# Attention products in pairs of 64 rows, with three score buffers

**Profiler page.** How to read it: one execution, slowest core, us unless ns; L and a number is a source line. 1 busy time by engine, 2 the same in 40 slices (tenths; PEclk the granted TensorE clock), 3 DMA queues, 4 the chain that set the end, 5 groups by cost and what they waited for, 6 DMA issues and landing times. The chain is left out here.

```text
span 792.5 us, 17816 instructions
## 1 busy us (share of the span) xinstructions
PE 680.4 (86%) x6797; PEld 485.5 (61%) x6797; DVE 617.2 (78%) x1179; ACT 528.4 (67%) x840; POOL 309.7 (39%) x500
## 2 busy tenths in 40 slices
PE   4988869999999999774999699999999998905882
PEld 2666545667766767653666547767667666705672
DVE  4899966888888788896987648788877878982883
ACT  3377878777777777373677787777777773722552
POOL 2246663333333335306433333333333344061775
PEclk9689978999999999995998889999999998955997
DMA  7910008999999988114000079999999991024461
GB/s 242 253 43 1 1 1 157 168 169 173 170 169 170 173 161 148 54 54 141 21 2 1 1 133 167 173 169 172 169 167 174 170 164 56 1 81 134 146 188 43
DMA packets 58120, 94.74 MB, mean 120 GB/s; under 512 B 7088, under 2 KB 23730, under 8 KB 57780
## 3 DMA queue, kind: packets, MB, share of 16 engines
q0 software_dynamic: 39168, 73.47, 48.4%
q1 hardware_dynamic: 18020, 18.03, 8.2%
q10 hardware_dynamic: 848, 2.10, 0.7%
HBM read 14.82 MB, written 14.79 MB: 37 GB/s over the span
## 5 line engine op out<-in xcount | busy, mean ns | idle before, releaser
L1240 PE MATMUL banks<-q_T,k_T 128*128 128x512 f16 x1024 | 264.6, 385 | 2.4 <-ACT nm L573 1.5
L890 DVE TENSOR_TENSOR e_l<-e_f,e_h 128x1024 f16<-128x1024 f32 x172 | 211.3, 1246 | 52.2 <-DMA e_h<-e_f 49.8
L584 ACT ACTIVATE e_f<-banks,nbias,c_ 128x1024 f32<-128x1024 f32 x172 | 206.6, 1204 | 60.6 <-PE banks L1240 57.5
L1254 PE MATMUL banks<-v_mm,e_l 128*128 128x65 f16 x2048 | 206.9, 194 | 0.0
L1254 PEld LDWEIGHTS banks<-v_mm,e_l 128*128 128x128 f16 x2048 | 182.3, 98 | 26.7
L390 POOL DMA_DIRECT2D e_h<-e_f x166 | 88.3, 532 | 174.2 <-ACT e_f L584 161.4
L1254 PE MATMUL banks<-v_mm,e_h 128*128 128x129 f16 x1376 | 143.3, 222 | 4.5 <-DVE e_l L890 4.3
L1254 PEld LDWEIGHTS banks<-v_mm,e_h 128*128 128x128 f16 x1376 | 124.3, 98 | 25.0 <-DVE e_l L890 7.0
L1240 PEld LDWEIGHTS banks<-q_T,k_T 128*128 128x128 f16 x1024 | 84.6, 98 | 75.0 <-issue 5.0
L584 ACT ACTIVATE x_all<-banks,nbias,c_ 128x1024 f32<-128x1024 f32 x84 | 101.1, 1204 | 29.5 <-PE banks L1240 27.3
L890 DVE TENSOR_TENSOR e_l<-x_all,e_x 128x1024 f16<-128x1024 f32 x84 | 103.6, 1243 | 19.3 <-DMA e_x<-x_all 14.8
(11 more groups left out here) (260 smaller groups left out, 1150.9 us busy)
## 6 DMA issues: line engine op xcount, KB each, us to landing
e_h<-e_f POOLq DMA_DIRECT2D x166, 256.0 KB, 3.8
e_x<-x_all POOLq DMA_DIRECT2D x82, 256.0 KB, 3.8
x_all<-x SPq DMA_DIRECT2D x12, 512.0 KB, 4.3
rows_d<-e_x SPq DMA_DIRECT2D x1, 5180.0 KB, 25.6
k_T<-rows_d SPq DMA_DIRECT2D x20, 259.0 KB, 3.2
attn<-weT ACTq DMA_DIRECT2D x1, 2048.0 KB, 7.9
q_T<-wqkvT SPq DMA_DIRECT2D x1, 768.0 KB, 6.4
out<-k_T POOLq DMA_INDIRECT x40, 2.5
```

The source lines that it names most:

```text
L584: act.activation(whole[s % NEF], ps_S[s % 2], ACT.Exp, bias=bias_of(h), scale=CESC).then_inc(s_E, 1)
L890: dve.tensor_tensor(low[s % NLO], whole[s % NEF], high[s % NHI], ALU.subtract).then_inc(s_El, 1)
L1240: ins = pe.matmul(ps_S[k % 2][:, c * BANK:(c + 1) * BANK], kt, q_T[:, h * N + at:h * N + at + BANK], start=(a == 0), stop=(a == 1), skip_g ...
L1254: ins = pe.matmul(ps_O[:, q // 2, q % 2, 0:w], e[:, q * P:(q + 1) * P], v_mm[:, at, 0:w], start=(j == 0 and q % 2 == 0 and w == VW), stop= ...
```

**Starting point.**

| | before |
|---|---|
| median of 3 runs | 791.05 us |
| profiled execution: its own time | 794.32 us |
| profiled execution: span | 792.5 us |
| TensorE matmul, busy | 680.4 us (86%) |
| VectorE, busy | 617.2 us (78%) |
| ScalarE, busy | 528.4 us (67%) |
| GpSimd, busy | 309.7 us (39%) |

**Task.**

```python
def attention(x):                      # x: (2, 2048, 256)
    xn = layernorm(x, ln_gamma, ln_beta)
    q, k, v = (heads(xn @ w.T) for w in (w_q, w_k, w_v))      # (2, 4, 2048, 64)
    qn = rmsnorm(q, q_gamma) * 64 ** -0.5
    kn = rmsnorm(k, k_gamma)
    attn = softmax(einsum('bhid,bhjd->bhij', qn, kn))
    out = einsum('bhij,bhjd->bhid', attn, v)
    return merge(out) @ w_o.T + b_o

x = x + layernorm(attention(layernorm(x)))
chosen = argmax(x @ gate_w.T)
x = x + layernorm(x + (x @ expert_w[chosen].T))
```

**Change tried.**

- Scores: the product of the low parts of q and k is left out; the other three products run over 64 partitions each, the upper and the lower half side by side on different banks. `q_T` is stored with high and low swapped for every second bank of queries.
- Values: each product of 128 keys becomes two over 64 keys, and the upper and lower halves run side by side on different query tiles. The low value half adds into the same 65 columns as the high one, so the output needs two banks and not four, and a third score buffer takes the two that come free.
- The pairs are kept apart by waits on TensorE's own semaphores (`s_half`, `s_outer`, `s_PV`).
- VectorE multiplies the outputs by the inverse sums when it moves them out, two steps into the next block; GpSimd's pass at the end of the batch and the halves' sum are gone. The factor `CIV` moves into the output weights.
- ScalarE casts every eighth step, which the DMA cast before.

```diff
-    ps_S = [bank(0, 2), bank(2, 2)]
-    ps_O = bank(4, 4).rearrange("p (b c) -> p b c", c=BANK)[:, :, 0:2 * VS].rearrange(
-        "p b (q c) -> p b q c", c=VS)[:, :, :, 0:VW]
+    ps_S = [bank(2 * i, 2) for i in range(3)]
+    ps_O = bank(6, 2).rearrange("p (b c) -> p b c", c=BANK)[:, :, 0:QT // 2 * (DH + 1)].rearrange(
+        "p b (q c) -> p b q c", c=DH + 1)
...
     def act_casts(s):
-        return s % ALL == ALL - 3
+        return s % ALL == ALL - 3 or s % 8 == 7 and s % ALL < ALL - END
...
     # VectorE, move_out
-    dve.reciprocal(sums.rearrange("p (b q) -> p b q", q=2), ps_O[:, :, :, DH]).then_inc(s_Oev, 1)
-    for i in range(2):
-        at = local * QT + i * QT // 2
-        dve.tensor_reduce(attn[:, at:at + QT // 2, :].rearrange("p (b q) c -> p b q c", q=2),
-                          ps_OV[:, 2 * i:2 * i + 2, :, :, :], AX.X, ALU.add).then_inc(s_Oev, 1)
+    dve.reciprocal(inverse, ps_O[:, :, :, DH]).then_inc(s_rl, 1)
+    dve.wait_ge(s_rl, unit + 1)
+    for i in range(2):
+        at = qb * QT + i * QT // 2
+        dve.tensor_tensor(attn[:, at:at + QT // 2, h, :], ps_O[:, i, :, 0:DH], spread(inverse[:, i, :], 2, DH), ALU.mult).then_inc(s_Oev, 1)
...
     # TensorE, one step
+    UP, DOWN = slice(0, DH), slice(DH, P)
+
+    def score_product(s, rows, a, c, start, stop):
+        h, qb, j = s // STEPS % H, s % STEPS // NT, s % NT
+        at = h * N + qb * QB + c * BANK
+        return pe.matmul(ps_S[s % ALL % 3][:, c * BANK:(c + 1) * BANK], k_T[rows, a, h * N + j * P:h * N + (j + 1) * P],
+                         q_T[rows, at:at + BANK], start=start, stop=stop, skip_group_check=True)
+
+    def value_products(s, rows, q):
+        j = s % NT
+        first = rows == (UP, DOWN)[q // (QT // 2)] and q % (QT // 2) == 0
+        v = v_mm[rows, j * H + s // STEPS % H, :]
+        o = ps_O[:, q // (QT // 2), q % (QT // 2), :]
+        at = slice(q * P, (q + 1) * P)
+        return ((o, high[s % NHI][rows, at], v[:, 0:DH + 1], first and j == 0),
+                (o[:, 0:DH], high[s % NHI][rows, at], v[:, DH + 1:VW], False),
+                (o, low[s % NLO][rows, at], v[:, 0:DH + 1], False))
+
+    def side_by_side(up, down):
+        for u, d in zip(up, down):
+            for out, l, r, start in (u, d):
+                ins = pe.matmul(out, l, r, start=start, stop=False, skip_group_check=True)
+        return ins
+
+    def step(s):
+        i = s - LAG
+        unit = i // NT
+        pe.wait_ge(s_E, s - 2)
+        score_product(s, UP, 0, 0, True, False)
+        score_product(s, DOWN, 1, 1, True, False)
+        score_product(s, UP, 1, 0, False, False)
+        score_product(s, DOWN, 0, 1, False, False).then_inc(s_half, 1)
+        pe.wait_ge(s_El, i + 1)
...
+        if i > 0:
+            pe.wait_ge(s_PV, i)
+        for q in range(QT // 2):
+            ins = side_by_side(value_products(i, UP, q), value_products(i, DOWN, q + QT // 2))
+        ins.then_inc(s_outer, 1)
+        done = s // ALL * (ALL - LAG) + s % ALL - LAG + 1
+        pe.wait_ge(s_half, done)
+        score_product(s, UP, 0, 1, False, True)
+        score_product(s, DOWN, 1, 0, False, True).then_inc(s_S, 1)
+        pe.wait_ge(s_outer, done)
+        for q in range(QT // 2):
+            ins = side_by_side(value_products(i, UP, q + QT // 2), value_products(i, DOWN, q))
+        ins.then_inc(s_PV, 1)
```

More of the change, by code:

```diff
@@ L24, in build @@
     LAG = 6
+    OUT = 2
     NEF, NHI, NLO = 6, 6, 4
@@ L58, in build @@
         v_mm = sb("v_mm", [P, NT * H, VS], f16)
-        attn = sb("attn", [P, H * NQB * QT, DH], f32)
+        attn = sb("attn", [P, NT, H, DH], f32)
         e_f = sb("e_f", [P, 4, QB], f32)
@@ L85, in build @@
         k32 = k_T[:, :, :].rearrange("p a n -> p (a n)").bitcast(f32)
-        q32 = q_T[:, :].bitcast(f32)
-        xa = [q32[:, i * 2 * D:(i + 1) * 2 * D].rearrange("p (t d) -> p t d", d=D) for i in range(NP)]
+        heads_out = attn[:, :, :, :].rearrange("p t h d -> p t (h d)")
         x1_all = k32[:, 0:NT * RW].rearrange("p (t d) -> p t d", d=RW)
@@ L126, in build @@
         nbias = sb("nbias", [P, H], f32)
-        rl = sb("rl", [P, H * NT], f32)
+        rl = sb("rl", [P, 2, QT], f32)
         e_f2 = e_f32[:, 2 * QB:]
@@ L162, in bank @@
             return banks[:, i * BANK:(i + n) * BANK]
-        ps_S = [bank(0, 2), bank(2, 2)]
-        ps_O = bank(4, 4).rearrange("p (b c) -> p b c", c=BANK)[:, :, 0:2 * VS].rearrange(
-            "p b (q c) -> p b q c", c=VS)[:, :, :, 0:VW]
-        ps_OV = bank(4, 4).rearrange("p (b c) -> p b c", c=BANK)[:, :, 0:2 * VS].rearrange(
-            "p b (q s c) -> p b q c s", q=2, s=2)[:, :, :, 0:DH, :]
+        ps_S = [bank(2 * i, 2) for i in range(3)]
+        ps_O = bank(6, 2).rearrange("p (b c) -> p b c", c=BANK)[:, :, 0:QT // 2 * (DH + 1)].rearrange(
+            "p b (q c) -> p b q c", c=DH + 1)
         ps_T = bank(0, 2).rearrange("p (k c) -> p k c", k=KH)
@@ L187, in build @@
         ps_gm = bank(5)[:, 0:NE]
-        raw_we = attn[:, :, :].rearrange("p t d -> p (t d)").rearrange("p (k n) -> p k n", k=KH)
+        raw_we = attn[:, :, :, :].rearrange("p t h d -> p (t h d)").rearrange("p (k n) -> p k n", k=KH)
         raw_q = q_T[:, :].bitcast(f32)
@@ L205, in build @@
         s_o = [sem(f"s_o{i}") for i in range(NOT)]
+        s_half, s_outer = sems("half outer")
         s_cast = [sem(f"s_cast{i}") for i in range(NHI)]
         s_id, s_ones, s_wf, s_qg, s_q2 = sems("id ones wf qg q2")
-        s_at, s_xr, s_tid, s_wI, s_wr, s_wl2 = sems("at xr tid wI wr wl2")
+        s_xr, s_tid, s_wI, s_wr, s_wl2 = sems("xr tid wI wr wl2")
         s_prep, s_const, s_ws, s_woc, s_wgc, s_bc, s_wm, s_b2, s_bq, s_wl = sems("prep const ws woc wgc bc wm b2 bq wl")
@@ L241, in spread, with swapped @@
             return ap.to_broadcast(shape)
+        def swapped(at):
+            return at * P // BANK % 2
         def groups(body):
@@ L390, in _ @@
                         pool.dma_start(high[s % NHI], whole[s % NEF]).then_inc(s_cast[s % NHI], 16)
[L392 to L395, removed]
                 def name_tokens(gi):
@@ L408, in scatter @@
                                                 in_=x1_all[:, i, :], in_offset=None).then_inc(s_sc, 16)
[L410 to L420, removed]
+                pool.wait_ge(s_S, (b + 1) * ALL)
                 for gi in range(NG):
@@ L511, in high_qk @@
                         act.wait_ge(s_T2, n - 1)
-                    act.activation(qs[:, :, 0:DH], qn.rearrange("p (h d) -> p h d", d=DH), ACT.Copy).then_inc(s_hi, 1)
-                    act.activation(qs[:, H:, 2 * DH:], qn[:, D:].rearrange("p (h d) -> p h d", d=DH), ACT.Copy).then_inc(s_hi, 1)
+                    for first, at in ((0, 2 * DH), (H, 0)) if swapped(n % NT) else ((0, 0), (H, 2 * DH)):
+                        act.activation(qs[:, first:, at:at + DH], qn[:, first * DH:].rearrange("p (h d) -> p h d", d=DH), ACT.Copy).then_inc(s_hi, 1)
                 def move_q(n, at):
@@ L583, in exp_step @@
                         act.wait_ge(s_El, s - NEF + 1)
-                    act.activation(whole[s % NEF], ps_S[s % 2], ACT.Exp, bias=bias_of(h), scale=CESC).then_inc(s_E, 1)
+                    act.activation(whole[s % NEF], ps_S[s % ALL % 3], ACT.Exp, bias=bias_of(h), scale=CESC).then_inc(s_E, 1)
                     j = s - 1
@@ L589, in exp_step @@
                         act.wait_ge(s_E, j + 1)
-                        if j < NHI:
-                            act.wait_ge(s_init, 16)
                         act.activation(high[j % NHI], whole[j % NEF], ACT.Copy).then_inc(s_EhA, 1)
@@ L741, in centre_output_weights @@
                 dve.wait_ge(s_woc, 1)
-                dve.tensor_scalar(wosum[:, :], wosum[:, :], 1.0 / D, None, ALU.mult).then_inc(s_woc, 1)
+                dve.scalar_tensor_tensor(out=wosum[:, :], in0=wosum[:, :], scalar=1.0 / D, in1=CIV.to_broadcast([P, KH]),
+                                         op0=ALU.mult, op1=ALU.mult).then_inc(s_woc, 1)
                 dve.wait_ge(s_woc, 2)
-                dve.tensor_tensor(raw_wo, raw_wo, spread(wosum[:, :], 2, D), ALU.subtract).then_inc(s_woc, 1)
+                dve.scalar_tensor_tensor(out=raw_wo, in0=raw_wo, scalar=CIV, in1=spread(wosum[:, :], 2, D),
+                                         op0=ALU.mult, op1=ALU.subtract).then_inc(s_woc, 1)
                 dve.tensor_reduce(bsum[:, :], bo_row[:, :], AX.X, ALU.add).then_inc(s_bc, 1)
@@ L812, in low_qk @@
                     qs = qk_s[t % 2]
+                    hi = 2 * DH * swapped(at)
                     dve.tensor_tensor(qs[:, :, DH:2 * DH], qk_n[t % 2].rearrange("p (h d) -> p h d", d=DH),
-                                      qs[:, :, 0:DH], ALU.subtract).then_inc(s_lo, 1)
+                                      qs[:, :, hi:hi + DH], ALU.subtract).then_inc(s_lo, 1)
                     dve.wait_ge(s_q2, n + 1)
@@ L890, in parts, with move_out @@
                     dve.tensor_tensor(low[s % NLO], whole[s % NEF], high[s % NHI], ALU.subtract).then_inc(s_El, 1)
```

(77 more changed lines are left out.)

**Effect.** The edit cost 8.0% of the run time.

The changed kernel takes 854.3 us (median of 10 runs) against 790.7 us (median of 10): the ratio is 1.080, with a 95% interval of 1.078 to 1.083. It is slower by 64 us. One of the ten runs, 915.1 us at a granted clock of 0.64 instead of 0.93, is left out of the ratio.

What follows compares the result with a forecast made beforehand. The prediction took TensorE to set the pace in the steady attention: 0.13 us less in each of 244 steps, 32 us, and 1 us less for GpSimd's normalising, gave 760 us, with a range of 742 to 798 us.

Steps and rivals of the forecast that it cites:

- what TensorE costs while it runs: TensorE's steady attention step: scores plus values, 1.36 to 1.42 us against 1.55 us before.
- 0.65 us for the scores: Score products of a step: three quarters of 0.86 us, if two products over 64 rows really run at the same time.
- 0.71 to 0.77 us for the values: Value products of a step: 0.65 us for columns plus a surcharge of 0.06 or 0.12 us for 48 products.
- I take 1.42 us: 0.13 us less in each of 244 changed steps: Steady attention: a step of 1.42 us, allowing for jitter and short gaps, saves 32 us in all.
- The surcharge of three times the products: Value products: 2.4 ns each above their columns, 0.06 us a step if once a pair, 0.12 us if on each.
- The strongest way to the other side: Value products overlap only in part: values 1.03 us, a step 1.68 us, about 823 us; slower overall had chance 0.24.
- The other engines: Steady attention, nearly as full as TensorE: ScalarE 1.36 us a step, VectorE 1.31, DMA engines about 1.25.
- The moving out of the outputs: VectorE's work in the steady attention: adds 0.09 us a step to VectorE, but stays off the path.
- The end of a batch: GpSimd's normalising, which the change removes, lies mostly beside other work: 1 us less in all.

**Why the prediction was wrong.**

The forecast was 760 us, by a step of 1.42 us instead of 1.55; measured were 854.3 us against 790.7.

**The main cause: TensorE's instructions do not arrive fast enough.** The change raises them from 40 to 108 a step (20 and 54 products, each with its weight load). They come in blocks of 256, one DMA packet of 16 KB each. At the running pace a block is used up in 3.3 us, but one arrived every 4.4 us, so TensorE stood still once in nearly every block, mostly 127 products apart, for 0.1 to 2.1 us, even in the middle of a run of products. Of 28 such gaps in 500 to 640 us, 27 end 1.2 to 1.6 us after a packet of the instruction queue has landed. A step takes 1.81 us on average and 1.40 us while it runs, and these gaps are most of the 0.41 us between: 13.1 us in 210 to 300 us is 0.26 us a step, and the first products behind a gap are slower as well. A wait for the moving out of the outputs adds 0.04 us, and late casts a little.

Three experiments show it. With three value products made two (the low value half then stays beside the high one and is not added), so 76 instructions a step, and pairs, own waits and casts unchanged, the kernel took 775.3 us, 79 us less than with 108, and the waits for instructions in 210 to 300 us fell from 13.1 to at most 1.2 us. With the kernel before left as it was but its columns cut into 56 products a step instead of 20, the same gaps appeared and it took 845.5 us instead of 790.5; a little less than half of these 55 us are gaps, the rest is a running step of 1.67 us instead of 1.55. With the value products over 128 rows, 60 instructions a step, TensorE had no gaps for instructions at all.

The Trainium skill, page "Runtime: NRT & Kernel Launch", section "Instruction fetch mechanics", says that an engine's instructions are refilled in blocks of 16 KiB, which are 256 instructions. The trace agrees: 0.52 MB in 32 packets, and gaps 127 products with their weight loads apart. The same section calls the cost of crossing such a boundary mostly hidden. That holds for the kernel before, where a block lasts 10 us; in the changed kernel the measurement decides, and the gaps at these boundaries cost most of 0.41 us a step.

**Right: what TensorE costs while it runs.** For a step of TensorE the prediction had 0.65 us for the scores, three quarters of 0.86, if the halves run at the same time; the chain shows 0.43 + 0.22 us. It had 0.71 to 0.77 us for the values; measured is 0.76 us. A step of 1.42 us was expected, and 1.40 us is what runs between the gaps.

**The step that failed** is the one from that sum to the time: "I take 1.42 us: 0.13 us less in each of 244 changed steps". The surcharge of three times the products was looked for in the products (2.4 ns each) and not in the supply of their instructions, which had no term in the sum: a block arrived each 4.4 us where 3.3 us were needed. The row to ask was the instruction queue of the page before: 55 packets for 13594 matmuls and weight loads, 10 us for a block in the attention. Times 40 / 108 and times 1.40 / 1.55 this gives 3.3 us for a block. No row of before shows that 3.3 us is too short, but it shows that a supply is asked for three times its rate, and that is a risk with a price. Instead of 0.13 us less, a step became 0.27 us longer (1.81 against 1.54 us on average), and the two attention stretches 68 us longer together.

**The strongest way to the other side had the right sign and the wrong mechanism.** As the main risk the prediction named that the 48 value products overlap only in part, a step of 1.68 us and 823 us. That would have cost 1.03 us; the 48 products take 0.76 us, so it is not overlap that fails.

**The other engines.** ScalarE, VectorE and the DMA engines were expected nearly full, at 1.25 to 1.36 us a step. As TensorE was late, they never got there: they are busy 71%, 69% and 73% of the window 500 to 640 us. With 76 instructions a step they do limit now and then: the step runs in 1.36 us but averages 1.49, as casts come in that land only after 4.5 us.

**The moving out of the outputs was said to stay off the path, and that was wrong too.** At the first value product of each block of 1024 queries, once in 16 steps, TensorE waits for it. In the changed kernel it waits 0.71 us, for instance until 244.44 us, which is 0.10 us after VectorE's multiplication ends; with 76 instructions a step it waits 1.3 us. The kernel before shows no such wait of TensorE in 210 to 300 or 500 to 640 us. It is 0.04 us a step in the changed kernel, so even without the gaps for instructions 1.42 us was somewhat too good.

**The end of a batch** was right to be left small: outside the two attention stretches the profiled run is shorter by 13 us (384.4 against 397.8 us), but the kernel before with its columns cut smaller, which is unchanged there, is shorter by 8 us as well (389.9 us), so no more than a few of these are the change's.

**What to carry to other kernels.**

Count the instructions of the busiest engine per microsecond before and after, not only the columns or the bytes: here TensorE ran freely with 256 instructions per 10 us, nearly so when it would use them in 4.6 us, and stood still when it wanted them in 3.8 or 3.3 us, though each product was as fast as hoped. A halved or cut product is a second instruction and a second weight load; if two narrow products share their stationary operand, make them one wide one first, which here was worth 79 us (with the sum of the two halves still to be made). A gap called "issue" that returns after the same number of instructions, even where the program has no wait, points to the supply of instructions. The word alone does not: some gaps of that name were a wait of the program for VectorE.

**What the runs showed of the hardware.**

- Two products over 64 rows each, on the upper and the lower half and on different banks, run at the same time: four of 512 columns take 0.43 us, as two over 128 rows do (0.86 us for four in the kernel before).
- A change between products over 64 and over 128 rows costs about 0.1 us, each time: with four changes a step, every stretch was 0.08 to 0.11 us longer. Products over 128 rows are not slower by themselves: in the kernel before with its columns cut smaller, which has no such change, 24 value products of the same shapes take 0.74 us (251.28 to 252.02 us), and 0.94 us in the two stretches of 12 here. The Trainium skill, page "TensorEngine Tiling (Array Packing)", section "Key Properties", says that switching the tiling mode drains the engine; the trace agrees in that each change costs time, of this size. That is why keeping all products of the steady part over 64 rows, as the change does, was sound.
- A block of 256 instructions took 4.4 us to come round with the DMA engines 73% busy and 4.0 us with them 29% busy. In the changed kernel a packet of the instruction queue takes about 1.0 us, TensorE goes on 1.2 to 1.6 us after it has landed, and the next packet starts about 1.7 us after that (medians or range in 500 to 640 us). Why the next packet does not start sooner stays open: the queue is busy for 1.7% of the 16 engines' time, so its bandwidth is not what runs out.
- After a gap the first products come more slowly too: 22 value products took 0.51 us behind the gap of 564.32 us, where 24 take 0.37.
